# Ordering the nodes of a graph network by degree: counting over levels in place of pairwise ranks, and edge arrays loaded in pieces over two queues

**Trace summary.** How to read it: one execution, slowest core, us unless ns; L and a number is a source line. 1 busy time by engine, 2 the same in 40 slices (tenths; PEclk the granted TensorE clock), 3 DMA queues, 4 the chain that set the end, 5 groups by cost and what they waited for, 6 DMA issues and landing times. The chain is left out here.

```text
span 10683.5 us, 91403 instructions
## 1 busy us (share of the span) xinstructions
PE 3393.1 (32%) x16349; PEld 2854.6 (27%) x16350; DVE 4930.0 (46%) x14493; ACT 2459.5 (23%) x7194; POOL 6924.5 (65%) x7153
## 2 busy tenths in 40 slices
PE   3013222322243332423342222534444123242223
PEld 2001110222242222322232222423333123232223
DVE  4944443255554555455545555578887211121111
ACT  0300000122232222322232222244443222220000
POOL 0137777577767777577757777266664677737775
PEclk9995555566666666666676666766666566666666
DMA  2020000122222222122212222133332222212222
GB/s 30 8 45 2 2 2 4 36 53 54 54 44 52 53 54 53 42 54 53 53 42 53 54 54 50 55 91 89 89 90 59 76 53 53 53 44 53 53 53 53
DMA packets 367820, 524.23 MB, mean 49 GB/s; under 512 B 230148, under 2 KB 246958, under 8 KB 367322
## 3 DMA queue, kind: packets, MB, share of 16 engines
q0 software_dynamic: 244288, 480.25, 17.9%
q1 hardware_dynamic: 111424, 39.55, 1.8%
q10 hardware_dynamic: 11994, 3.15, 0.3%
HBM read 473.04 MB, written 49.42 MB: 49 GB/s over the span
## 5 line engine op out<-in xcount | busy, mean ns | idle before, releaser
L1176 POOL DMA_INDIRECT rows<-table_d,meta x3328 | 3188.3, 958 | 1111.6 <-issue 1003.3
L1196 PE MATMUL ps_total<-weighted_rows,ident 128*128 128x129 f32 (+1 forms) x8320 | 1776.4, 395 | 3778.7 <-ACT weighted_rows L1215 1572.1
L1196 PEld LDWEIGHTS ps_total<-weighted_rows,ident 128*128 128x128 f32 x8320 | 1599.0, 276 | 3956.5 <-ACT weighted_rows L1215 3071.6
L1281 DVE TENSOR_TENSOR prod<-rows,q_rows 128x258 f32<-128x258 f32 x1664 | 624.6, 424 | 1391.4 <-DMA rows<-table_d,meta 875.9
L1176 POOL DMA_INDIRECT rows<-pairs_d,meta x832 | 814.1, 979 | 446.3 <-issue 240.4
L1215 ACT ACTIVATE weighted_rows<-rows,corr 128x129 f32<-128x129 f32 x3328 | 998.8, 389 | 6.7
L976 POOL DMA_INDIRECT list_out_d<-tile_rec,tile_idx x784 | 799.8, 1020 | 254.4 <-issue 246.9
L1036 POOL DMA_INDIRECT tile_rows<-rows_d,tile_meta x833 | 785.9, 943 | 264.6 <-issue 253.3
L1036 POOL DMA_INDIRECT tile_rows<-table_d,tile_meta x833 | 785.8, 943 | 264.4 <-issue 253.3
L1045 DVE TENSOR_TENSOR sums<-sums,tile_sums 128x129 f32<-128x129 f32 x98 | 28.4, 290 | 1823.7 <-PE tile_sums L1086 1823.7
L1242 DVE SCALAR_TENSOR_TENSOR sums<-sums,corr,ps_total 128x129 f32 x1696 | 593.8, 350 | 412.9 <-DVE sums L1242 181.6
(11 more groups left out here) (469 smaller groups left out, 5818.9 us busy)
## 6 DMA issues: line engine op xcount, KB each, us to landing
rows<-table_d,meta POOLq DMA_INDIRECT x3328, 2.5
tile_rows<-table_d,tile_meta POOLq DMA_INDIRECT x833, 2.5
tile_rows<-rows_d,tile_meta POOLq DMA_INDIRECT x833, 2.5
rows<-pairs_d,meta POOLq DMA_INDIRECT x832, 2.8
list_out_d<-tile_rec,tile_idx POOLq DMA_INDIRECT x784, 2.1
meta<-list_in_d SPq DMA_DIRECT2D x260, 32.0 KB
tiles<-tiles_in_d SPq DMA_DIRECT2D x260, 0.0 KB
table_d<-h_rows,perm_in POOLq DMA_INDIRECT x245, 2.2
```

The source lines that it names most:

```text
L1176: pool.indirect_dma_start(rows[q][:, j, 0:width], None, table_d, bass.IndirectOffsetOnAxis(meta[q][:, j, number:number + 1], 0)).then_inc( ...
L1196: mm = pe.matmul(total[:, b, 0:W], k.ident[:], wide[:, j % WS, :], start=(j == b * J), stop=(j == b * J + J - 1))
L1281: own(dve.tensor_tensor(prod[:, js, :], rows[q][:, js, :], k.q[:, ds(tk[b], 1), :].to_broadcast([P, J, P + 1]), ALU.mult))
```

**Old kernel.**

- Time, median of 3 runs: 10689.3 us
- Profiled execution, its own time (span): 10683.5 us
- GpSimd busy: 6924.5 us (65%)
- VectorE busy: 4930.0 us (46%)
- TensorE busy: 3393.1 us (32%)
- ScalarE busy: 2459.5 us (23%)
- Edge arrays, first load to first use: 15.15 to 80.53 us
- Degree counting, first to last product: 88 to 193 us
- Sort stage, first instruction to last: 194 to 571 us

**Reference program.**

```python
edge_index = jnp.stack([src, dst])
h = jnp.maximum(_layernorm(x, axis=-1), 0.0)
x = x + _L0_gnn_ref(h, edge_index, ...)            # 4 attention layers: segment max, exp, segment sum
h = jnp.maximum(_layernorm(x, axis=-1), 0.0)
x = x + _L1_gnn_ref(h, edge_index, edge_type_2, ...)  # 8 heads, 2 relations
h = jnp.maximum(_layernorm(x, axis=-1), 0.0)
x = x + _L2_gnn_ref(h, edge_weight1, ..., edge_index) # weighted mean of neighbours
h = jnp.maximum(_layernorm(x, axis=-1), 0.0)
x = x + _L3_gnn_ref(h, edge_index, ...)            # degree-normalised sum
```

**Patch.** The loads of an edge array are cut into rows 0 to 111, rows 112 to 126 and the short last row; two arrays go over SyncE's queue and two over ScalarE's. The sort stage is written anew. Degrees are cut at 39 and compared with 40 levels (a 0/1 array of 40 x 49 for each lane); sums over the levels, two products that add over lanes and one scan give every node its rank, with ties in the order of lane, then tile. The ordered node numbers, degrees and edge starts are then formed by 49 accumulated products of a one-hot matrix over lanes with columns placed by tile, instead of going through memory. The maximum degree of each tile comes from a transpose, and the block map from two products of comparisons. The records' fill now comes after the tile sums, ahead of the blanking of the slot lists. The ends of two loops read their count from memory again. The level and mask constants, the flags and the scheduling numbers are worked out as before and are left out below.

```diff
+WHOLE = EFULL // 16 * 16
...
-        def load(sp, out, array):
-            sp.dma_start(out[0:EFULL, 0:NCH], array[0:EFULL * NCH].rearrange("(p c) -> p c", c=NCH)).then_inc(m["loaded"], 16)
-            sp.dma_start(out[EFULL:EFULL + 1, 0:EREST], array[EFULL * NCH:E].rearrange("(p c) -> p c", p=1)).then_inc(m["loaded"], 16)
+        def load(queue, out, array):
+            for p0, p1 in ((0, WHOLE), (WHOLE, EFULL)):
+                queue.dma_start(out[p0:p1, 0:NCH], array[p0 * NCH:p1 * NCH].rearrange("(p c) -> p c", c=NCH)).then_inc(m["loaded"], 16)
+            queue.dma_start(out[EFULL:EFULL + 1, 0:EREST], array[EFULL * NCH:E].rearrange("(p c) -> p c", p=1)).then_inc(m["loaded"], 16)
 
         with nc.Block() as block:
             @block.gpsimd
@@ -172,13 +174,17 @@
             def _(sp):
                 sp.wait_ge(m["blank"], 4)
                 load(sp, raw["src"], src)
-                load(sp, raw["dst"], dst)
                 load(sp, raw["kind"], kind)
-                load(sp, k.weight_f, weight)
+
+            @block.scalar
+            def _(act):
+                act.wait_ge(m["blank"], 4)
+                load(act, raw["dst"], dst)
+                load(act, k.weight_f, weight)
 
             @block.vector
             def _(dve):
-                dve.wait_ge(m["loaded"], 8 * 16)
+                dve.wait_ge(m["loaded"], 12 * 16)
...
-                dve.wait_ge(m["keys_in"], 16)
-                dve.wait_ge(m["deg_in"], 16)
-                for t in range(TD):
-                    if t:
-                        own.wait()
-                        own(dve.tensor_scalar(junk_v[:, 0:P * t], row16[:, 0:P * t], degc[:, t:t + 1], None, ALU.is_ge, ALU.add,
-                                              accum_out=above[:, 0, t:t + 1]))
-                    own(dve.tensor_scalar(junk_v[:, P * t:P * t + P], row[:, P * t:P * t + P], keys[:, t:t + 1], None, ALU.is_gt,
-                                          ALU.add, accum_out=above[:, 1, t:t + 1]))
-                    own(dve.tensor_scalar(junk_v[:, P * t + P:], row16[:, P * t + P:], degc[:, t:t + 1], None, ALU.is_gt, ALU.add,
-                                          accum_out=above[:, 2, t:t + 1]))
-                own.wait()
-                own(dve.tensor_tensor(rank[:, 0:TD], above[:, 0, :], above[:, 1, :], ALU.add))
-                own.wait()
-                own(dve.tensor_tensor(rank[:, 0:TD], rank[:, 0:TD], above[:, 2, :], ALU.add))
...
-                own(dve.tensor_tensor(part[:], mine[:], deg[:].unsqueeze(1).to_broadcast([P, T, T]), ALU.mult))
-                own.wait()
-                dve.tensor_reduce(smax[:], part[:], AX.X, ALU.max).then_inc(m["slots"], 1)
-                dve.wait_ge(m["slots_max"], 1)
...
-                    own(dve.tensor_tensor(big[:], cum[:].unsqueeze(1).to_broadcast([P, NBLK // 4, T]),
-                                          blk[:, q].unsqueeze(2).to_broadcast([P, NBLK // 4, T]), ALU.is_le))
-                    own.wait()
-                    own(dve.tensor_reduce(tm[:, q], big[:], AX.X, ALU.add))
...
-            @block.scalar
-            def _(act):
-                act.wait_ge(m["keys_ready"], 1)
-                act.dma_start(deg_d.rearrange("(h l) -> l h", l=P), deg16[:], allow_slow_non_contiguous=True).then_inc(m["deg_out"], 16)
-                act.wait_ge(m["deg_out"], 16)
-                act.dma_start(row16[:], deg_d.partition_broadcast(P)).then_inc(m["deg_in"], 16)
-                act.wait_ge(m["keys_in"], 16)
-                with act.Fori(0, (T - TD) // TA) as i:
-                    for j in range(TA):
-                        act.activation(junk_a[:], row[:], ACT.Sign, bias=nkeys[:, ds(i * TA + (TD + j), 1)],
-                                       accum_out=rank[:, ds(i * TA + (TD + j), 1)]).then_inc(m["act_ranked"], 1)
-                        act.wait_ge(m["act_ranked"], i * TA + (j + 1))
-
-            @block.gpsimd
-            def _(pool):
-                pool.iota(blk[:], [[1, NBLK]], base=0, channel_multiplier=NBLK, allow_small_or_imprecise_dtypes=True)
-                pool.iota(ep0[:], [[EPOCH, NEP]], base=0, channel_multiplier=0, allow_small_or_imprecise_dtypes=True)
-                if runs is not None:
-                    pool.affine_select(earlier[:], k.ones[:], [[1, P]], ALU.is_gt, 0.0, base=0, channel_multiplier=-1).then_inc(m["run_masked"], 1)
-
-                pool.wait_ge(m["slots"], 1)
-                pool.partition_all_reduce(sall[:], smax[:], P, RMAX).then_inc(m["slots_max"], 1)
-                pool.wait_ge(m["info"], 1)
-                for t in range(T):
-                    pool.indirect_dma_start(perm_d, bass.IndirectOffsetOnAxis(rank_i[:, t:t + 1], 0), info[:, t, :], None
-                                            ).then_inc(m["scattered"], 16)
...
+LEVELS = 40
+WORDS = 512
+MAPP = NG * (S // J_IN) // WORDS
...
+                own(dve.tensor_tensor(at_level[:, :, 1:], level[:].unsqueeze(1).to_broadcast([P, LEVELS, T]),
+                                      level_no[:].unsqueeze(2).to_broadcast([P, LEVELS, T]), ALU.is_equal))
+                own.wait()
+                dve.tensor_reduce(level_count[:], at_level[:, :, 1:], AX.X, ALU.add).then_inc(m["level_known"], 1)
+
+                runs.fill(dve, own)
+                own.wait()
+                dve.sem_inc(m["run_filled"], 1)
+                dve.wait_ge(m["run_next"], 32)
+                own(dve.tensor_tensor(back[:], key[:, 0:NCH], key[:, 1:NCH + 1], ALU.is_gt))
+                own.wait()
+                dve.tensor_reduce(known[:, T:T + 1], back[:], AX.X, ALU.add).then_inc(m["run_known"], 1)
...
+                own(dve.tensor_tensor_scan(level_upto[:], level_ps[:, 1, 0:LEVELS], zeros[:], 0.0, ALU.add, ALU.add))
+                own(dve.tensor_tensor(level_upto[:], level_upto[:], level_ps[:, 1, 0:LEVELS], ALU.subtract))
+                own(dve.tensor_tensor(at_level[:, :, 0], level_upto[:], level_ps[:, 0, 0:LEVELS], ALU.add))
+                own(dve.tensor_tensor_scan(upto_level[:].rearrange("p l t -> p (l t)"), keep[:].rearrange("p l t -> p (l t)"),
+                                           at_level[:].rearrange("p l t -> p (l t)"), 0.0, ALU.mult, ALU.add))
+                own(dve.tensor_tensor(upto_level[:, :, 1:], upto_level[:, :, 1:], at_level[:, :, 1:], ALU.mult))
+                own(dve.tensor_reduce(rank[:], upto_level[:, :, 1:].rearrange("p l t -> p t l"), AX.X, ALU.add))
+                own(dve.tensor_scalar(rank_i[:], rank[:], 1.0, None, ALU.subtract))
...
+                for g in range(NGT):
+                    t = slice(g * GT, (g + 1) * GT)
+                    own(dve.tensor_tensor(mine[:, t], k.iota_t[:].unsqueeze(1).to_broadcast([P, GT, T]),
+                                          tf[:, t].unsqueeze(2).to_broadcast([P, GT, T]), ALU.is_equal))
+                    own(dve.tensor_tensor(to_lane[:, t], lanes[:].unsqueeze(1).to_broadcast([P, GT, P]),
+                                          pf[:, t].unsqueeze(2).to_broadcast([P, GT, P]), ALU.is_equal))
+                    own.wait()
+                    for r, fact in enumerate((k.node, deg, start)):
+                        own(dve.tensor_tensor(moved[:, t, r], mine[:, t], fact[:, t].unsqueeze(2).to_broadcast([P, GT, T]), ALU.mult))
+                    own.wait()
+                    dve.sem_inc(m["spread"], 1)
+                dve.wait_ge(m["sorted"], 1)
+                dve.tensor_copy(deg_p[:], moved_ps[:, T:2 * T]).then_inc(m["degrees"], 1)
+                own(dve.tensor_copy(perm[:], moved_ps[:, 0:T]))
+                own(dve.tensor_copy(runs.start[:], moved_ps[:, 2 * T:3 * T]))
...
+                dve.wait_ge(m["blocks_summed"], 1)
+                own(dve.tensor_copy(cum[:], cum_ps[:, 0, 0:T]))
+                own(dve.tensor_copy(end_i[:, 0:1], cum_ps[0:T, 1, 0:1]))
+                own(dve.memset(base[:, 0:1], 0.0))
+                own(dve.tensor_scalar(base[:, 1:T], cum_ps[:, 0, 0:T - 1], float(J * P), None, ALU.mult))
+                own(dve.tensor_reduce(flags[:, 2:3], cum_ps[0:1, 2, 0:T], AX.X, ALU.max))
...
+                own(dve.tensor_scalar(past[:], lanes[0:T, :], end_f[:, 0:1], None, ALU.is_gt))
+                own(dve.tensor_scalar(same[:], lanes[0:T, :], end_f[:, 0:1], None, ALU.is_equal))
+                own(dve.tensor_scalar(inner[:], block_no[:], end_f[:, 1:2], None, ALU.is_ge))
...
+                fill(dve, own)
+                own.wait()
...
+                own(dve.tensor_tensor(mine[:], mine[:], base[:].unsqueeze(1).to_broadcast([P, T, T]), ALU.mult))
+                own(dve.tensor_reduce(place[:], mine[:], AX.X, ALU.add))
+                own(dve.tensor_tensor(place[:], place[:], pf[:], ALU.add))
...
+            @block.tensor
+            def _(pe):
+                pe.wait_ge(m["masked"], 6)
+                pe.wait_ge(m["level_known"], 1)
+                pe.matmul(level_ps[:, 0, 0:LEVELS], earlier[:], level_count[:], start=True, stop=True)
```

(134 more changed lines are left out.)

134 lines of the change are left out of this document (48 added, 86 removed).

**After the run.** The edit saved 3.2% of the run time.

The changed kernel takes 10346.3 us (median of 4 runs, 10341.27 to 10352.11), the kernel before 10693.6 us in 4 runs beside it. The ratio is 0.9678, with a 95% interval of 0.9665 to 0.969, so the change is worth some 347 us. The profiled execution of the changed kernel spans 10344.4 us, 339.1 us less than that of before.

What follows compares the result with a forecast made beforehand. The prediction took the edge-load wait and a serial node stage, mostly VectorE ranking, to be on the path: 10689 - 54 - 291 + 3 = 10347 us, given as 10350, range 10310 to 10400.

Steps and rivals of the forecast that it cites:

- The loads: Edge-array wait before the node stage: pieces of 112 and 15 rows spread over engines leave 12 us, a gain of 54.
- The sort stage: Node stage, 194 to 572 us, serial with nothing beside it: 87 us against 378, a gain of 291.
- 15-row pieces: Small pieces of the cut edge loads: 8 us if still on one engine, within 12 us for all loads.
- Levels, ranks, keys, run records: Sort stage: level counting about 10 us, a scan 5, fills and keys 13; 28 us in the sum.
- One-hot products: Sort stage: 18 us, with small waits 21, TensorE's 18 us of products hidden under VectorE; entered as 25 in the sum.
- Small dependent steps: Sort stage: small dependent steps and TensorE round trips, 9 us; such waits called likelier under-counted than over-counted.
- Fill of the edge records: Sort stage: filling the records, now later, 5 us.
- Blanking, map store, start of next stage: End of the sort stage: four blanking transfers of 4 us each and the map's store, 20 us, covering the place sums.
- The rival: Later gathers and scatters: ties by lane before tile could cost 3.5%, about 10700 us; called unlikely, chance of slower 0.02.
- reading two loop counts again: End-of-loop register loads, happening a few times only: a cost of at most 3 us.

Runs made afterwards that it cites:

- the best one: Changed kernel with the records' fill moved behind the blanking release and a 96-column memset ahead of the scan in one loop half: 10315.5 us, ratio 0.9642 to before.

**Why the prediction was right.**

The prediction said 10350 us (10310 to 10400), from a sum of 10347; the kernel takes 10346.3.

**What made the kernel faster** is the sort stage, which ran with nothing beside it and shrank from 379.4 to 82.6 us, 297 us, and within it the ranking, in which VectorE had been busy for 220 of 223 us with comparing keys in pairs: with only the pairwise comparisons and their key exchange replaced by counting over levels, the stage behind it started 238.4 us earlier. One-hot products and the new map in place of 49 scatters and a read back brought the remaining 58. The edge loads brought another 57 us. Together that is 354 us; later stages gave back some 14 of them in the traces, which differ by 339.1 us where the medians of the timed runs differ by 347.

**The loads.** The prediction read from the 24 GB/s at a DMA share of 0.06 that one of 16 engines carried a 127-row transfer, and took the cut to spread it, 54 us. It measured 57, and the experiments hold up the reading: two queues with uncut loads left the wait at 80 us, while the cut loads on a single queue ended it at 23.5 us. The one part put too high was the 15-row pieces, for which the prediction allowed 8 us on one engine, of 12 in all; the whole took 9, and the loads' packets (32 short ones for each array: 16 + 15 + 1) fit 15 engines for these pieces.

**The sort stage, term by term.** It was summed per element from rows of the kernel before:

| Term | Predicted us | Measured us |
|---|---|---|
| Levels, ranks, keys, run records | 28 | 28.4 (137.2 to 165.6) |
| One-hot products | 25 | 23.5 (165.6 to 189.1) |
| Small dependent steps | 9 | 6.0 (189.1 to 195.1) |
| Fill of the edge records | 5 | 5.0 (195.1 to 200.1) |
| Blanking, map store, start of next stage | 20 | 19.7 (200.1 to 219.8) |
| Sum | 87 | 82.6 |

The prediction has a slip here: it prices the one-hot step at 21 us and enters 25 in the sum, without saying for what; with 21 the forecast would have been 10343 us. In the trace the step took 23.5 us, of which VectorE waited 2.2 for the last group's products. That VectorE and not TensorE paces this step was right: 20.7 us busy against 16.2. So was the serial reading of the stage: doubling the levels cost 16.5 us, the growth of the passes and no less. Small dependent steps were expected to be under-counted; they were over-counted by 3 us.

**The blanking as the tail.** Moving the fill of the records behind the blanking's release took 4.4 us off the stage.

**The rival.** The prediction named the new order of ties as the way to a slower kernel, through the gathers and scatters that follow it. The four attention passes' gathers last 1044 to 1048 us each in the changed kernel and 1048 to 1050 before, so the order costs nothing. The 3 us that it put down for reading two loop counts again were not measured by themselves.

**What the prediction did not have, and where it was lucky.** A loop of 784 scatters that the change doesn't touch lost 14 us. Some 6 of them are 47 scatters that met a VectorE scan at a worse moment and took 1.75 in place of 1.62 us; nearly all of the rest is that a scatter takes 969 ns in place of 958, for which no cause was found. The end of the kernel lost 6 us more in the traces, at a lower clock of TensorE, and moves by up to 20 us with that clock from trace to trace. The sum of 10347 us lands within 1 us of the measured time because the sort stage and the loads gained some 9 us more than forecast, which has nothing to do with these losses: the mechanism was right, the last few us are luck.

**What to carry to other kernels.**

A stage behind a barrier, with no other work beside it, can be priced from per-element rows of the same engine, and is then worth its full length. Look for a transfer at a DMA share near one sixteenth and cut its row count to one with a large divisor; another queue does nothing for it. After a change, compare the stages that were not touched as well: here a scan that started 0.1 us ahead of a scatter in each of 47 rounds cost 36 us, and a memset of 0.14 us in front of the scan took them back.

**What the runs showed of the hardware that was not expected.**

**A GpSimd scatter that starts during a VectorE pass with two inputs in SBUF is held until that pass ends; one that starts first is not held.** A scatter that starts 0.10 us into a 1.08 us scan takes 1.75 us; one that starts 0.03 or 0.12 us before it takes 0.96 or 0.97, and the scan then runs beside it in its usual 1.08 us. Over 47 rounds this is 36 us (1059.6 against 1023.5 us for the loop, when nothing but a memset of 0.14 us ahead of the scan was added).

Not every pass does it. In the changed kernel a scatter that starts 0.05 us into a reduction, a pass with one input, takes its 0.97 us; one that starts 0.07 us into a comparison of two arrays takes 1.34:

```profile
553.90 0.56 DVE L914 TENSOR_REDUCE tile_rank<-own_rank 128x8 f32<-128x392 f32 x1
553.95 0.97 POOL L966 DMA_INDIRECT list_out_d<-tile_rec,tile_idx  x1 [0.30 <-issue]
...
561.51 0.57 DVE L900 TENSOR_TENSOR tile_hot<-hi,iota_hi 128x392 f32<-128x392 bf16 x1
561.58 1.34 POOL L966 DMA_INDIRECT list_out_d<-tile_rec,tile_idx  x1 [0.30 <-issue]
```

A pass with one input in SBUF and the other in PSUM, TensorE's result memory, doesn't either, as the kernel with only the ranks counted shows:

```profile
628.62 0.85 DVE L897 TENSOR_TENSOR own_rank<-tile_before,tile_hot 128x392 f32<-128x392 f32 x1
628.63 0.96 POOL L952 DMA_INDIRECT list_out_d<-tile_rec,tile_idx  x1 [0.30 <-issue]
```

The comparison, with both inputs in SBUF, meets the tenth scatter of 43 rounds in every kernel of the study, the best one too, and no run tried to remove this: 43 times 0.37 us are 16 us more in the same loop. Nor does every scatter that starts during such a pass lose time: a scan that ends 0.09 us after the scatter's start leaves it at 0.97 us, one that ends 0.38 us after it makes it 1.15.

The Trainium skill (SBUF — State Buffer, Who interferes with whom) says that the two engines share one pair of ports, an exclusive lock, and that a VectorE instruction with two inputs in SBUF contends with a GpSimd instruction that reads SBUF; of VectorE's two-port modes it says that whoever issues first holds the pair for the whole instruction. The traces agree where the scan or the comparison starts first. They show no lock the other way round: the scan that starts 0.03 to 0.12 us into a scatter is not lengthened.

**The end of the kernel takes 60 to 81 us, as TensorE's granted clock goes.** The stretch from the last gather to the end has the same 223 matrix products on record in each trace. Windows of it in the kernel before, in the changed kernel, and in the changed kernel with four GpSimd memsets more:

```profile
10621.00:10683.00 62.00, 39.95 (x223) 28.98 (x223) 16.69 (x20) 6.33 (x7) 1.32 (x2) 0.80 0.22 55
```

```profile
10276.00:10344.00 68.00, 45.60 (x223) 32.31 (x223) 16.69 (x20) 6.34 (x7) 0.98 (x2) 0.70 0.20 50
```

```profile
10293.00:10375.00 82.00, 60.19 (x223) 41.98 (x223) 16.70 (x20) 6.34 (x7) 0.94 (x1) 0.52 0.17 41
```

At a mean clock of 0.80, 0.70 and 0.52 of the full 2.4 GHz the stretch takes 62, 68 and 82 us, and TensorE's busy time goes from 40 to 60 us while VectorE's stays at 16.7; busy time times clock is 31 to 32 us in all three. In the third kernel the clock stays at its lower level (0.50, 1.2 GHz) from 10307 us to the end; in the kernel before it is at the upper one (1.00, 2.4 GHz) from 10653 to 10680 us. Before the stretch TensorE had been busy for 49 of 176 us in the changed kernel, in short bursts between gathers, at a mean clock of 0.63. With the old loads put back, the dense stages between the attention passes took up to 6 us longer at a clock of 0.74 in place of 0.76; that the clock is the whole of this difference was not tested. Between the loop of scatters and the last pass the traces of the fourteen kernels differ by up to 16 us too (7737 to 7753 us), and for this no cause was shown. Together this sets a floor of some 10 to 20 us under what a timed difference can mean here, which is why the 4.4 us of the moved fill could be seen in the trace alone.

**Left open.** Plain indirect scatters take 958 or 959 ns (median) in all kernels that keep the scatters and read back of the old sort stage, and 969 or 970 in all that have the new one, while the gathers of the attention passes stay at 944 or 945. Three memory buffers declared again, the old loads, and up to four instructions more in GpSimd's program did not bring the 958 back; the cause was not found. It is worth about 9 us in the loop of 784 scatters.
